# Four heads' q and k turned in whole 128x128 blocks and placed in 96-row stacks by small transfers

**Profile.** One profiled execution on the slowest core, in us unless ns is written; L12 is line 12 of the kernel. 1 busy time (PEld: TensorE's weight loads), 2 busy tenths in 40 slices (PEclk: granted clock), 3 DMA queues, 4 the chain that ended last, 5 costly groups with the idle time before them and its releaser, 6 DMA issues.

```text
span 1542.8 us, 25957 instructions
## 1 busy us (share of the span) xinstructions
PE 1431.6 (93%) x8680; PEld 979.2 (63%) x8680; DVE 1010.6 (66%) x2722; ACT 490.2 (32%) x905; POOL 516.3 (33%) x1000
## 2 busy tenths in 40 slices
PE   5999999698999999999999998999999999999995
PEld 4777777574557655765666566656765576667553
DVE  6777777663875686568656855685668466847682
ACT  2222122112351443135313531353135214431532
POOL 0454444542340343035212521252125213421421
PEclk9989999889999999999999999999999999999997
DMA  6232323244674357335733663366337534752532
GB/s 210 90 109 82 123 82 123 71 127 154 208 249 120 93 191 250 70 96 191 247 70 96 205 233 69 96 211 227 73 102 234 195 74 137 235 169 63 161 113 34
DMA packets 140093, 219.28 MB, mean 142 GB/s; under 512 B 18641, under 2 KB 86225, under 8 KB 139937
## 3 DMA queue, kind: packets, MB, share of 16 engines
q1 hardware_dynamic: 123824, 191.88, 35.8%
q0 software_dynamic: 16144, 25.74, 9.1%
HBM read 183.90 MB, written 33.98 MB: 141 GB/s over the span
## 4 chain that ended last, share of the span: by engine, by line
PE 54%; issue 18%; DVE 3%; ACT 2%; DMA 1%; POOL 1%; DVEq 0%; SPq 0%; POOLq 0%; ACTq 0%
PE ring L1157 8%; PE ea L1134 6%; PE ring L57 6%; PE ring L1237 5%; PE eb L1134 5%; PE ring L1172 5%; PE ring L1186 5%; PE sum_bank L1202 5%; PE o_bank L1202 5%; PE eb L1222 4%; DVE stack_q L1104 2%; ACT stack_q L972 1%; ACT prob L945 1%; DMA wgu<-in_w_up 1%; PE ea L1142 1%
## 5 line engine op out<-in xcount | busy, mean ns | idle before, releaser
L810 POOL TENSOR_TENSOR pool_idle<-pool_zero 128x1 f32<-128x1 f32 x296 | 68.8, 232 | 814.1 <-PE ea L1124 352.8
L1035 DVE CUSTOM_DVE_ANT_0 ring<-ring,mask 128x512 f32<-128x512 f32 (+3 forms) x512 | 234.4, 519 | 55.1 <-issue 55.1
L945 ACT ACTIVATE prob<-ring 128x512 f32<-128x512 f32 x320 | 163.4, 613 | 0.1
L57 PE MATMUL ring<-w_h,xo_h 128*128 128x512 f32 x384 | 155.7, 406 | 2.8 <-DVE xo_l L1058 1.4
L57 PE MATMUL ring<-w_h,xo_l 128*128 128x512 f32 x384 | 152.2, 396 | 0.0
L57 PE MATMUL ring<-w_l,xo_h 128*128 128x512 f32 x384 | 152.1, 396 | 0.0
L77 POOL DMA_INDIRECT slots<-entry,row_u x128 | 135.3, 1057 | 37.3 <-issue 36.5
L1042 DVE RECIPROCAL t<-sum_bank 128x512 f32<-128x512 f32 x32 | 107.4, 3358 | 59.8 <-PE sum_bank L1202 59.1
L1186 PE MATMUL ring<-stack_q,stack_k 98*128 98x512 f32 (+3 forms) x512 | 118.6, 350 | 19.5 <-ACT stack_q L972 10.1
L1157 PE MATMUL ring<-ident,parts 128*96 128x128 f32 x1024 | 123.6, 274 | 8.4 <-POOL parts L857 6.6
L1186 PEld LDWEIGHTS ring<-stack_q,stack_k 98*128 98x128 f32 x512 | 82.2, 188 | 69.0 <-issue 23.5
(11 more groups left out here) (161 smaller groups left out, 2615.0 us busy)
## 6 DMA issues: line engine op xcount, KB each, us to landing
wgu<-in_w_gate SPq DMA_DIRECT2D x64, 768.0 KB, 6.7
wgu<-in_w_up SPq DMA_DIRECT2D x64, 768.0 KB, 8.2
wdn<-in_w_down SPq DMA_DIRECT2D x64, 768.0 KB, 6.0
x_in<-in_x SPq DMA_DIRECT2D x8, 1024.0 KB, 6.0
xn_rows<-xn SPq DMA_DIRECT2D x8, 1024.0 KB, 4.3
out_rows<-y_out SPq DMA_DIRECT2D x32, 256.0 KB, 2.0
qk<-xn_rows SPq DMA_DIRECT2D x8, 1024.0 KB, 12.2
out_rows<-wo_out POOLq DMA_DIRECT2D x8, 1024.0 KB, 10.1
```

The lines of the kernel that those rows point to most:

```text
L57: last = nc.tensor.matmul(out, left(a, c), right(b, c), start=(m == 0), stop=(m == len(terms) - 1))
L945: nc.scalar.activation(to, scores, ACT.Exp, scale=SCALE).then_inc(exp_done, 1)
L1035: last = nc.vector.tensor_tensor_reduce(out=part, in0=part, in1=mask[:, S - width:S], scale=1.0, scalar=-3e38, op0=ALU.add, op1=ALU.max, a ...
```

**Timings so far.**

- time, median of 3 runs (lowest to highest): 1544.41 us (1540.26 to 1545.42)
- span of the profiled execution: 1542.8 us
- busy PE / DVE / ACT / POOL: 93% / 66% / 32% / 33%
- chain that ended last: PE 54%, issue 18%, DVE 3%, ACT 2%
- stack transposes on PE (L1157): 1024, 123.6 us busy, 8% of the chain
- weight load of these transposes: 106.2 us busy, beside the matmuls
- copies of the stacks on DVE (L1024) / ACT (L929): 128, 87.9 us / 128, 74.2 us
- transfers, mean and share of 16 engines (q1): 142 GB/s, 35.8%
- from a group's gate and up products to the next group's: 24.8 us
- nine projections ahead of the first stack of a sequence: 782.89 to 808.09 us, 2.8 us each

**Task.**

```python
q = q * cos + rotate_half(q) * sin
k = k * cos + rotate_half(k) * sin
scores = jnp.einsum('bhqd,bhkd->bhqk', q, k) / math.sqrt(HD)      # HD = 32
scores = jnp.where(causal, -jnp.inf, scores)
attn = jax.nn.softmax(scores, axis=-1)
out = jnp.einsum('bhqk,bhkd->bhqd', attn, v)
```

**Modification.** PE transposes whole 128x128 blocks: four heads of q, and four of k, each into one bank (8 transposes a group in place of 32). ACT copies the bank as the high part, DVE subtracts for the low part. SyncE then issues 12 transfers of high and 8 of low blocks (32 rows each, 64 or 128 KB), which place them in the stacks; the stacks are double-buffered by group. The turning of group g+1 is moved to the middle of group g's scores. At a sequence's start the expert's down product and the second v projection now stand between the last turn and the first scores. To make room, some tiles share memory (`wo_out` is now `qk[:, 1]`, `heT` is `he`, `t1` is gone).

```diff
+            def place(i, g):
+                n = NG * i + g
+                u = g % 2
+                sp.wait_ge(turn_hi, START + 2 * (n + 1))
+                for h in range(GH):
+                    rows = slice(HD * h, HD * (h + 1))
+                    sp.dma_start(stack[0:HD, u, :, h, :].bitcast(F32), turned[0][rows, :, :].bitcast(F32)).then_inc(stack_hi_in, 16)
+                    sp.dma_start(stack[2 * HD:3 * HD, u, 0, h, :].bitcast(F32), turned[0][rows, 0, :].bitcast(F32)).then_inc(stack_hi_in, 16)
+                    sp.dma_start(stack[HD:2 * HD, u, 1, h, :].bitcast(F32), turned[0][rows, 1, :].bitcast(F32)).then_inc(stack_hi_in, 16)
+                sp.wait_ge(turn_lo, START + 2 * (n + 1))
+                for h in range(GH):
+                    rows = slice(HD * h, HD * (h + 1))
+                    sp.dma_start(stack[HD:2 * HD, u, 0, h, :].bitcast(F32), turned[1][rows, 0, :].bitcast(F32)).then_inc(stack_lo_in, 16)
+                    sp.dma_start(stack[2 * HD:3 * HD, u, 1, h, :].bitcast(F32), turned[1][rows, 1, :].bitcast(F32)).then_inc(stack_lo_in, 16)
             def sequence(i, more):
-                for g in range(1, PAIRS):
+                place(i, 0)
+                for g in range(1, NG):
                     gate_up(i, g)
+                    place(i, g)
                     down(i, g)
...
-                duplicate(0)
...
+                def turn_high(g, j):
...
+                    nc.scalar.activation(turned[0][:, j], bank_of("turn", g, j)[:], ACT.Copy).then_inc(turn_hi, 1)
...
+                def turn_low(g, j):
...
+                    nc.vector.tensor_tensor(turned[1][:, j], bank_of("turn", g, j)[:], turned[0][:, j].bitcast(F32),
+                                            ALU.subtract).then_inc(turn_lo, 1)
...
                 for g in range(NG):
-                    peaks(g)
+                    peaks(g, 0)
+                    if g < NG - 1:
+                        turn_low(g + 1, 0)
+                        turn_low(g + 1, 1)
+                    peaks(g, 1)
+                    peaks(g, 2)
...
+                def turn(g, j):
+                    b = acquire("turn", g, j)
+                    pe.wait_ge(qk_ready, START + 2 * NT * i + NT * (j + 1))
+                    for t in range(NT):
+                        last = nc.tensor.transpose(b[:, t * P:(t + 1) * P], qk[:, j, t, g * P:(g + 1) * P], ident[:])
+                    last.then_inc(ring_full, 1)
...
                         if m == 0:
-                            pe.wait_ge(k_ready, START + GH * (NG * i + g) + 1)
+                            pe.wait_ge(stack_hi_in, START + 16 * 3 * GH * (NG * i + g + 1))
+                            pe.wait_ge(stack_lo_in, START + 16 * 2 * GH * (NG * i + g + 1))
...
-                if not is_first(i):
-                    expert_down(0)
                 pe.wait_ge(xo_lo, START + KC * (i + 1))
...
+                project(0, 1)
+                project(1, 1)
+                turn(0, 0)
+                project(2, 1)
+                project(3, 1)
                 project(0, 2)
+                turn(0, 1)
+                project(1, 2)
                 if is_first(i):
                     pe.wait_ge(const_set, 1)
-                stack(0)
+                else:
+                    expert_down(0)
                 for g in range(NG):
                     scores(g, 0)
                     if g:
                         sums(g - 1)
-                    else:
-                        project(1, 2)
+                    if g < NG - 1:
+                        turn(g + 1, 0)
+                        turn(g + 1, 1)
...
-                    if g < NG - 1:
-                        stack(g + 1)
                     if next_pair and g < NG - 1:
                         expert_turn(i, g + 1)
```

More of the change, by code:

```diff
@@ L619, in stage_two @@
         v = sb("v", [P, NT, H])
-        t1 = sb("t1", [P, H])
         t2 = sb("t2", [P, H])
-        parts = sb("parts", [P, 2, NT, GH, SPLIT], F32R)
-        stacks = [sb(f"stack_{a}", [P, GH, S], F32R) for a in "qk"]
+        turned = [sb(f"turned_{a}", [P, 2, S], F32R) for a in "hl"]
+        stack = sb("stack", [P, 2, 2, GH, S], F32R)
         prob = sb("prob", [P, GH, PW])
-        wo_out = sb("wo_out", [P, NT, H])
         wgu = sb("wgu", [P, 2, 2, KC, I])
@@ L630, in stage_two @@
         he = sb("he", [P, I])
-        heT = sb("heT", [P, IC, P])
+        heT = he[:].rearrange("p (c n) -> p c n", c=IC)
         ye = sb("ye", [P, H])
@@ L638, in stage_two @@
         table = sb("table", [P, E // 2, 2])
-        table_s = sb("table_s", [CAP, E, 2])
+        table_s = ye[0:CAP, 0:2 * E].rearrange("p (e c) -> p e c", c=2)
         row_g = sb("row_g", [P, E // 2], U32)
@@ L654, in stage_two @@
         rope_read, qk_ready, v_ready = count("rope_read"), count("qk_ready"), count("v_ready")
-        part_hi, part_dup, part_lo = count("part_hi"), count("part_dup"), count("part_lo")
-        q_ready, k_ready = count("q_ready"), count("k_ready")
+        turn_hi, turn_lo = count("turn_hi"), count("turn_lo")
+        stack_hi_in, stack_lo_in = count("stack_hi_in"), count("stack_lo_in")
         s_read, shift_hi, shift_lo, shift_in = count("s_read"), count("shift_hi"), count("shift_lo"), [count("shift_in0"), count("shift_in1")]
@@ L690, in v_uses, with turn_use @@
             return [(("v", t), v_ready, t + 1) for t in tiles]
-        def stack_uses(g):
-            return [(("stack", g, h, j), (q_ready, k_ready)[j], GH * g + h + 1) for h in range(GH) for j in range(2)]
+        def turn_use(g, j):
+            return [(("turn", g, j), turn_lo, 2 * g + j + 1)]
         def s_uses(g, part):
             return [(("s", g, m), s_read, S_N * g + m + 1) for m in S_PARTS[part]]
-        uses += [(("qk", t, j), rope_read, NT * j + t + 1) for j in range(2) for t in range(NT)]
-        uses += v_uses(0) + stack_uses(0)
+        rope_uses = [(("qk", t, j), rope_read, NT * j + t + 1) for j in range(2) for t in range(NT)]
+        uses += rope_uses[:6] + turn_use(0, 0) + rope_uses[6:] + v_uses(0) + turn_use(0, 1) + v_uses(1)
         for g in range(NG):
-            for part in range(3):
-                uses += s_uses(g, part) + (v_uses(part + 1) if g == 0 else [])
+            uses += s_uses(g, 0)
+            if g < NG - 1:
+                uses += turn_use(g + 1, 0) + turn_use(g + 1, 1)
+            uses += (v_uses(2) if g == 0 else []) + s_uses(g, 1) + (v_uses(3) if g == 0 else []) + s_uses(g, 2)
             uses += [(("shift", g), shift_in[1], 2 * (g + 1))]
@@ L708, in stage_two @@
                     uses += [(("t", g, pair, m), exp_done, done)]
-            if g < NG - 1:
-                uses += stack_uses(g + 1)
         uses += [(("wo", t), wo_ready, t + 1) for t in range(NT)]
@@ L714, in stage_two @@
         assert RING_N % 4 == 0
-        each = {xo_lo: KC, rope_read: 2 * NT, v_ready: NT, q_ready: NH, k_ready: NH, s_read: S_N * NG,
+        each = {xo_lo: KC, rope_read: 2 * NT, v_ready: NT, turn_lo: 2 * NG, s_read: S_N * NG,
                 shift_in[1]: 2 * NG, exp_done: EXPS * 2 * NG, wo_ready: NT}
@@ L784, in _ @@
             sp.dma_start(table[:], lists.rearrange("(q p) c -> p q c", p=P)).then_inc(table_in, 16)
-            sp.dma_start(table_s[:], lists.rearrange("(e p) c -> p e c", p=CAP)).then_inc(table_in, 16)
+            sp.dma_start(table_s, lists.rearrange("(e p) c -> p e c", p=CAP)).then_inc(table_in, 16)
+            def place(i, g):
[12 more added lines that the diff above has]
+                    sp.dma_start(stack[2 * HD:3 * HD, u, 1, h, :].bitcast(F32), turned[1][rows, 1, :].bitcast(F32)).then_inc(stack_lo_in, 16)
             def sequence(i, more):
-                for g in range(1, PAIRS):
+                place(i, 0)
+                for g in range(1, NG):
                     gate_up(i, g)
+                    place(i, g)
                     down(i, g)
@@ L792, in sequence @@
                     gate_up(i, PAIRS)
-                    sp.wait_ge(part_lo, START + 2 * NG * (i + 1))
                     load_x(i + 1)
@@ L849, in add_expert @@
                         compute_op=ALU.add).then_inc(added, 16)
[L851 to L857, removed]
                 def causal(g, pair):
@@ L881, in sequence @@
                         scatter(g)
-                    if g < NG - 1:
-                        duplicate(g + 1)
                     causal(g, 0)
@@ L891, in sequence @@
                 take_wait()
-                nc.gpsimd.dma_start(ov[bass.ds(i, 1)].rearrange("o p t c -> p (o t) c"), wo_out[:],
+                nc.gpsimd.dma_start(ov[bass.ds(i, 1)].rearrange("o p t c -> p (o t) c"), qk[:, 1],
                                     accum_op=ALU.add).then_inc(added, 16)
@@ L910, in expert_turned @@
                 act.wait_ge(heT_full, START + PAIRS * i + g + 1)
-                nc.scalar.activation(heT[:].rearrange("p k n -> p (k n)"), ea[:, 0:I], ACT.Copy)\
+                nc.scalar.activation(he[:], ea[:, 0:I], ACT.Copy)\
```

(97 more changed lines are left out.)

**Effect.** Run time went up by 5.9%.

The changed kernel took 1633.87 us (median of 4 runs, 1633.03 to 1635.02) against 1543.81 us for the kernel before in the same comparison: a ratio of 1.0589, with a 95% interval of 1.057 to 1.0607. It is about 90 us slower. The profiled execution spans 1631.4 us, 88.6 us more than before.

A forecast was written before the change was run, and what follows sets the result against it. TensorE, 93% busy, sets the end. Per sequence the start loses about 5 us, groups 1 and 2 gain 0 to 0.5 us, group 3 about 1.9 us: net 2 us lost, 16 over eight, giving 1560 us (1518 to 1598).

The forecast's parts named there:

- this exposed stack: At a sequence's start: high copy takes 11 to 12 us against about 5.6 us of PE work; first scores about 6 us later.
- the price of one issue: High copy at a sequence's start: 20 issues at an estimated 0.4 us each (0.46 us for a larger transfer).
- the gain from a projection moved ahead: At a sequence's start: the projection moved ahead of the first scores gives back 1 us, so the start loses about 5 us.
- The middle of a sequence: Later groups: old transposes covered a wait for masking; groups 1 and 2 gain 0 to 0.5 us, group 3 about 1.9 us.
- the expected gain: TensorE, per group: 3.86 us of transposes off, about 1 us of turns added; some 90 us over 32 groups, mostly returning as waits.
- The way to the other side: Sequence start: small transfers issue much faster, twenty land in about 6 us, each sequence gains 2.7 us: 1522 us; faster outcome 0.32.

**Why the prediction was wrong.**

The main cause: at the start of each of the eight sequences TensorE stands idle until 20 small transfers have been issued one after the other on SyncE's queue and the last has landed. These 8 waits are 85.1 us in the trace, of a measured loss of 90 us. With 18 of the 20 transfers left out in seven sequences the kernel took 1553.4 us in place of 1633.9; with the same twenty split over two issuing engines 1577.0 us; with the same bytes in eight wider transfers 1574.2 us.

That the 85.1 us nearly equal the loss is in part a balance: transposes were saved, and other new waits and a lower clock took about as much.

The direction and this exposed stack were forecast; the size was not. The kernel was to take 1560 us, 2 us more in each sequence, and 1633.87 us is well outside the forecast's range of 1518 to 1598. The sequence that was compared lost 10.9 us. Of the difference, 3.0 us lie ahead of the first scores (9.0 us lost where about 6 were forecast), 3.2 us from there to the row maxima of the first group (2.2 us lost where 1 us was to be gained) and 2.4 us in the second group (2.2 us lost where 0 to 0.5 were to be gained). The steps that failed are the price of one issue, the gain from a projection moved ahead, and the clock, which the sum did not have. Point by point:

- **The price of one issue was mis-sized.** The prediction took 0.4 us for a small transfer, reasoning down from 0.46 us for a large one. Measured: 0.64 us from issue to issue for 64 or 128 KB, and 0.62 us for 192 KB when eight wide transfers took the place of the twenty. The twenty issues take 12.8 us, and from the end of the last turn to the first scores it is 15.8 us, not 11 to 12. With 5.6 us of other work in that stretch the wait is 10.3 us, where 6 us were forecast. That the first scores moved by 3.0 and not 4.3 us more than forecast comes from terms that the sum did not have. Moving the expert's down product behind the projections uncovered a wait of 1.9 us for the low part of x (14.8 us in total), which the product had covered; and the kernel before had stood 2.4 us amid the x transposes and 0.8 us amid the stack transposes, which is gone.
- **The moved projection gave nothing back.** One of three projections amid the first group's scores was moved ahead of them, and that was to give back 1 us. But DVE needs 2.7 us from taking up the last scores to the row maxima, before and after, and that projection's place is where TensorE now waits 2.3 us for them (16.1 us in total). From the first scores to the row maxima it is 14.2 us in place of 12.1. With TensorE kept busy through the long wait, so that this stretch ran at the full clock, it was 12.6 us: still no gain. This is read from the traces; putting the projection back was not tried.
- **The clock was missing.** The granted clock is 0.60 in the long wait and 0.54 in the 6 us behind it, and 0.68 and 0.55 again behind the wait for the row maxima, where the expert's gate and up products took 7.4 us in place of 5.3. Before, these places ran at 1.00. The second fall is nearly all of the 2.2 us that were lost between the first two row maxima. Keeping TensorE busy with 40 spare products through the long wait brought the clock behind it to 1.00 and saved 11.5 us in all, so the clock behind the long wait is a side cost and not the main one. The second fall stayed in that kernel, and in the one with 18 transfers left out; that it is due to the shorter wait is argued from this and was not tried.
- **The middle of a sequence was right but for that.** Forecast: the second and third group gain 0 to 0.5 us and the fourth about 1.9 us, since the masking and not the transposes sets when the sums start, and DVE gets two more subtractions amid the maxima. Measured: the third group gained 0.25 us, the fourth 2.0 us, and the second lost the 2.2 us of the clock. The sums start 1.2 us late behind the masking in all 24 places (28.5 us in total). DVE's subtractions held the scores for 0.7 us where they stand (10.0 us in total).
- **Where the expected gain went.** The transposes fell by 80.6 us of busy time (123.6 to 43.0), and four new waits take 69.4 us of TensorE's time. The masks (28.5) and DVE's subtractions (10.0) stand where transposes stood; the row maxima (16.1) and the low part of x (14.8) stand where a projection and the down product were moved away. It fits that even with 18 of 20 transfers left out in seven sequences the kernel took 1553.4 us and was no faster than the one before, with one wait of 12.3 us left in it. The four were read from the trace and not tried one by one.
- **The way to the other side did not occur.** It needed small transfers to be issued much faster than large ones, with all twenty landed in about 6 us. From the first issue to the scores it was 15.1 us.

The Trainium skill, in "Perfetto Trace Analysis", section "DMA Optimizations", advises to balance transfers over the engines that can issue them where generating their descriptors is the bottleneck, seen as an issuing engine busy with slices. This trace agrees: SyncE's queue was solid with issues for 12.8 us, and two queues cut the wait in total from 85.1 to 33.0 us. The Trainium skill, in "DMA: Bandwidth & Descriptors", section "Rules for kernel authors", says to merge small transfers into a large one. The eight wide transfers agree with it: the same bytes, 31.9 us of waiting.

**What to carry to other kernels.**

Count transfers, not bytes, when something waits for the last of a batch on one queue: here each issue cost 0.62 to 0.64 us for 64 as for 192 KB, so twenty were 12.8 us before the landing. Price it where the data is made and needed soonest: the same twenty transfers were free in the later groups, turned some 20 us ahead of their use, and cost a wait of 10 us in each sequence where 5.6 us of other work lay between. And before counting a transpose's time as gain, look what it was covering: here the masking stood right behind it, and TensorE now waits 28.5 us for it in total. The same holds for work that is moved: the place that a projection left became a wait of 2.3 us, and the place that the down product left one of 1.9 us.

**What was not expected of the hardware.**

A transfer of 32 rows (64 KB) kept the queue 0.59 us and one of 96 rows (192 KB) 0.62 us, but the first of four weight loads of 768 KB only 0.37 to 0.59 us. The loads behind it took longer, up to 3.66 us for the fourth. What makes the first large one cheaper to issue was not tried. Two queues issued at the same time almost without slowing each other: 0.65 and 0.68 us apiece, against 0.64 us on one alone.
